# Sinkhorn's sums as small fp32 products on TensorE, and eight low halves of weights made by VectorE

## The edit

The sum over a token's experts and the sum over tokens become products with the plan itself: a transposed copy of the plan (`turned`) times the column scales gives the row sums, the plan times the row scales gives, for each pair of tiles in a half, the column sums, of which the matching ones are picked by `same_tile` and added over partitions by `same_expert`. An iteration has five small fp32 products in place of one, and four small operations on VectorE in place of six wide ones. The first column maximum is made by a transpose and a product, not by GpSimd's reduction over partitions. Two iterations are done ahead of step 3, and no iteration is in the step behind a span's end. The down product is turned round (four products of 128 columns whose result is already by token), so that the eight groups of transposes are left out, and the last expert is mixed straight from PSUM. VectorE makes the eight later low halves in steps 4 to 11. All four up products of the second mixture are made in the function ahead of the last one (`UP_EARLY`), and the numbers and places of the filler products are changed.

```diff
-UP_EARLY = 2
-FIRST_STEP, PACE = 0, (1, 1)
+UP_EARLY = FC
 front:
-                p.keep_running(bank[VALUES], 4)
+                p.keep_running(bank[VALUES], 4 if b < LAST else 14)
 ...
+                p.keep_running(bank[VALUES], 3)
                 pe.wait_ge(S["voT"], 1)
 ...
+                    p.keep_running(bank[OWN_TURN], 6)
                     pe.wait_ge(S["vo"], 1)
 Plan:
+    AHEAD = 2
-            self.nc.gpsimd.partition_all_reduce(self.col_max[:, :], self.col[:, :], P, RMAX).then_inc(self.S["col_maxed"], 1)
+        self.nc.tensor.transpose(self.cols_turned, self.col[:, :], self.p.ident[:, :]).then_inc(S["cols_turned"], 1)
+        self.nc.tensor.matmul(self.col_max, self.p.share[0:E0, :], self.peaks[:, :], start=True, stop=True).then_inc(S["col_maxed"], 1)
-            c.link(v.reciprocal(self.col_scale[:, :], self.total))
-            c.link(v.tensor_tensor(scaled[:], plan[:], self.by_col(self.col_scale), ALU.mult))
-        last = v.tensor_reduce(self.row[:, :], rows[:], AX, ALU.add)
-        c.link(v.reciprocal(self.row_scale[:, :], self.row[:, :]))
-        c.link(v.tensor_tensor(scaled[:], plan[:], self.by_row(self.row_scale), ALU.mult))
-        v.tensor_reduce(self.col[:, :], self.columns(scaled), AX, ALU.add).then_inc(S["col_summed"], 1)
+    def pe_turn(self, pe, span):
+        for h in range(HALVES):
+            last = self.nc.tensor.transpose(self.blocks[:, h * P:(h + 1) * P], self.half(h), self.p.ident[:, :])
+    def pe_rows(self, pe, i):
+        for h in range(HALVES):
+            last = self.nc.tensor.matmul(self.rows[:, h * PER_HALF:(h + 1) * PER_HALF], self.turned[:, h, :], self.col_scale[:, :], start=True, stop=True)
+    def pe_cross(self, pe, i):
+        for h in range(HALVES):
+            last = self.nc.tensor.matmul(self.cross, self.half(h), self.row_scale[:, h * PER_HALF:(h + 1) * PER_HALF], start=(h == 0), stop=(h == HALVES - 1))
+    def pe_fold(self, pe, i):
+            self.nc.tensor.matmul(self.sum, self.p.same_expert[:, :], self.part[:, :], start=True, stop=True).then_inc(S["folded"], 1)
+    def dve_rows(self, c, i):
+        v.reciprocal(self.row_scale[:, :], sums).then_inc(S["rows_scaled"], 1)
+    def dve_columns(self, c, i):
+        gather = v.scalar_tensor_tensor(out=self.own_tile[:, :], in0=self.cross, scalar=1.0, in1=p.same_tile[:, :], op0=ALU.mult, op1=ALU.mult,
+                                        accum_out=self.part[:, :])
+            c.link(v.reciprocal(self.inverse[:, :], self.sum))
+            v.tensor_scalar(self.col_scale[:, :], p.same_tile[:, :], self.inverse[:, 0:1], 1.0 / SHARE, ALU.mult, ALU.mult).then_inc(S["cols_scaled"], 1)
 gated_experts, TensorE:
-                nc.tensor.matmul(bank[Y][:, :], down[:, e, c, :], product[n % RING][:, :], start=(c == 0), stop=(c == FC - 1)).then_inc(S["narrowed"], 1)
+                    last = nc.tensor.matmul(bank[Y][:, of_tile], product[n % RING][:, of_tile], down[:, e, c, :], start=(c == 0 and t == 0),
+                                            stop=(c == FC - 1 and t == TT - 1))
-                    last = nc.tensor.transpose(bank[TURN][:, t * P:(t + 1) * P], yT[:, e, t * P:(t + 1) * P], p.ident[:, :])
-                    p.keep_running(bank[Y], 26)
+                if i is not None and not starts:
+                    plan.pe_rows(pe, i)
 ...
+                widen(n, gate, bank[n % PAIRS_UP * 2])
+                if starts:
+                    plan.pe_turn(pe, plan.span_start[i])
+                elif i is not None:
+                    plan.pe_cross(pe, i)
+                widen(n, up, bank[n % PAIRS_UP * 2 + 1]).then_inc(S["upped"], 1)
+                if starts:
+                    plan.pe_cross(pe, i)
+                elif i is not None:
+                    plan.pe_fold(pe, i)
                 if n >= LAG:
                     narrow(n - LAG)
 ...
+                if plan and n == plan.AHEAD:
+                    p.keep_running(bank[Y], 8)
+                    plan.pe_guarded_total(pe)
+                    p.keep_running(bank[Y], 8)
+                    for i in range(plan.AHEAD):
 ...
+                        plan.pe_cross(pe, i)
+                        p.keep_running(bank[Y], 3)
+                        plan.pe_fold(pe, i)
+                        p.keep_running(bank[Y], 3)
 gated_experts, GpSimd and VectorE:
-                for n in range(SPLIT_EARLY, 2 * E0):
-                    p.split["low"](pool, n)
+                if plan and FC <= n < FC + 2 * E0 - SPLIT_EARLY:
+                    p.split["low"](dve, n - FC + SPLIT_EARLY, v)
+            mix(bank[Y][:, :].rearrange("p (t d) -> p t d", t=TT), E0 - 1)
 latent_attention:
-                        if not attends and g == 2:
-                            p.keep_running(bank[Y], 14)
+                        if not attends and g >= 2:
+                            p.keep_running(bank[Y], 22 if g == 2 else 5)
 ...
+                    if j == 0 and g == 0:
+                        p.keep_running(o, 8)
 output_and_route:
+            p.keep_running(bank[UP[0]], 3)
             pe.wait_ge(S["yc"], 1)
 chosen_experts:
             if by_sign:
+                p.keep_running(bank[SPREAD[0]], 12)
                 count_zeros()
-            up()
-            if by_sign:
                 p.keep_running(bank[SPREAD[0]], 4)
                 turn_taken()
+                p.keep_running(bank[SPREAD[0]], 2)
```

More of the change, by code:

```diff
@@ L677, in __init__ @@
         self.span_start = {int(n) - s: i for i, (n, s) in enumerate(zip(ends, self.SPANS))}
+        self.step_of = [i if i < self.AHEAD else i + 1 + sum(n < i for n in self.span_end) for i in range(self.iterations)]
+        self.at = {n: i for i, n in enumerate(self.step_of)}
+        self.ends_at = {self.step_of[i]: span for i, span in self.span_end.items()}
+        self.started = lambda i: sum(n <= i for n in self.span_start)
+        self.ended = lambda i: sum(n < i for n in self.span_end)
@@ L679, in dve_guarded @@
     def dve_guarded(self, c):
         v, S, la, e, dve = self.nc.vector, self.S, self.p.la, self.e, c.eng
[L682 to L699, removed]
@@ new lines, in dve_guarded @@
+        c.link(v.tensor_reduce(self.row[:, :], la[:], AX, ALU.max))
+        v.tensor_tensor(la[:], la[:], self.by_row(self.row), ALU.subtract).then_inc(S["row_shifted"], 1)
+        dve.wait_ge(S["row_exped"], 1)
+        v.tensor_reduce(self.row[:, :], e[:], AX, ALU.add).then_inc(S["row_summed"], 1)
+        dve.wait_ge(S["row_logged"], 1)
+        c.link(v.tensor_tensor(la[:], la[:], self.by_row(self.row_log), ALU.subtract))
+        v.tensor_reduce(self.col[:, :], self.columns(la), AX, ALU.max).then_inc(S["col_peaked"], 1)
@@ new lines, in dve_guarded @@
+        dve.wait_ge(S["cols_turned"], 1)
+        c.link(v.tensor_reduce(self.peak[:, :], self.cols_turned, AX, ALU.max))
+        v.tensor_scalar(self.peaks[:, :], self.p.ident[0:E0, 0:E0], self.peak[:, 0:1], 1.0 / SHARE, ALU.mult, ALU.mult).then_inc(S["peaks_spread"], 1)
+        dve.wait_ge(S["col_maxed"], 1)
+        v.tensor_tensor(la[:], la[:], self.by_col(self.col_max), ALU.subtract).then_inc(S["col_shifted"], 1)
+        dve.wait_ge(S["col_exped"], 1)
+        v.tensor_reduce(self.col[:, :], self.columns(e), AX, ALU.add).then_inc(S["col_summed"], 1)
@@ L742, in dve_sums @@
+    def dve_rows(self, c, i):
+        v, S = self.nc.vector, self.S
         if i in self.span_start:
-            dve.wait_ge(S["opened"], self.span_start[i] + 1)
-            rows = plan
-        else:
-            dve.wait_ge(S["col_totaled"], self.GUARDED + i)
-            c.link(v.reciprocal(self.col_scale[:, :], self.total))
-            c.link(v.tensor_tensor(scaled[:], plan[:], self.by_col(self.col_scale), ALU.mult))
-            rows = scaled
-        last = v.tensor_reduce(self.row[:, :], rows[:], AX, ALU.add)
+            c.eng.wait_ge(S["opened"], self.span_start[i] + 1)
+            c.link(v.tensor_reduce(self.row[:, :], self.e[:], AX, ALU.add))
+            sums = self.row[:, :]
+        else:
+            c.eng.wait_ge(S["rows_summed"], i + 1 - self.started(i))
+            sums = self.rows
+        v.reciprocal(self.row_scale[:, :], sums).then_inc(S["rows_scaled"], 1)
@@ L789, in weigh @@
             c.link(v.tensor_tensor(out[:], first[k][:], e[:, :, k:k + 1].to_broadcast(shape), ALU.mult))
-        c.link(v.tensor_tensor(mix[:], mix[:], place[:], ALU.add))
+        return v.tensor_tensor(mix[:], mix[:], place[:], ALU.add)
     return prepare, pick, weigh
@@ L831, in _, with widen @@
         def _(pe):
[L832 to L843, removed]
+            def widen(n, matrix, o):
+                e, c = n // FC, n % FC
+                for i, (of_weight, of_token) in enumerate(SPLIT):
+                    last = nc.tensor.matmul(o[:, :], matrix[of_weight][:, e, c * P:(c + 1) * P], p.XT_parts[of_token][:, :],
+                                            start=(i == 0), stop=(i == len(SPLIT) - 1))
+                return last
             def narrow(n):
@@ L864, in _ @@
```

(85 more changed lines are left out.)

185 lines of the change are left out of this document (88 added, 97 removed).

## What the kernel has to compute

```python
def _sinkhorn(cost, n_iters=20, epsilon=0.05):
    la = cost / epsilon                                   # 4096 tokens x 8 experts
    for _ in range(n_iters):
        la = la - logsumexp(la, axis=-1, keepdims=True)   # each token over its experts
        la = la - logsumexp(la, axis=-2, keepdims=True)   # each expert over all tokens
    return jnp.exp(la)
pi = _sinkhorn(-(xf @ gate_W.T))
_, top_idx = top_k(pi, 2)
y = einsum('enf,edf->end', silu(g) * u, W_down)           # g, u: xf by W_gate, W_up; 8 experts of 512
out = sum over k of y[top_idx[:, k], n] * pi[n, k]
# second mixture: scores = softmax(x @ wg + bg); top 2; each expert keeps 256 tokens
# h = gelu(xg @ w1 + b1); out = h @ w2 + b2; layer norm of x + outs
```

## Where the time went without the edit

| what | before |
|---|---|
| time, median of 3 runs | 338.76 us (338.28 to 339.68) |
| profiled execution, its time | 339.95 us |
| its span, slowest core (7) | 338.4 us, granted clock 0.898 |
| its span, the other cores | 325.8 to 332.0 us, granted clock 0.927 to 0.952 |
| TensorE / VectorE / ScalarE / GpSimd busy | 82% / 66% / 36% / 22% |
| experts' steps, core 7 | from 99.95 us; the last down product's busy time ends at 208.77 |
| mix of the last expert, core 7 | 210.22 to 211.35 us |
| VectorE in 110 to 150 us, core 7 | 36.10 of 40 us |
| granted clock in 112 to 128 us | core 7 0.57; core 0 and 6 0.87; the others 0.91 to 1.00 |
| waits of TensorE for the column sums (`plan_col`) | 13.3 us in 17 waits |
| an iteration's six operations on VectorE, mean ns | 200, 510, 420, 353, 491, 626 |

### One profiled run, no edit

How to read it: one execution, slowest core, us unless ns; L and a number is a source line. 1 busy time by engine, 2 the same in 40 slices (tenths; PEclk the granted TensorE clock), 3 DMA queues, 4 the chain that set the end, 5 groups by cost and what they waited for, 6 DMA issues and landing times. The chain is left out here.

```text
span 338.4 us, 4329 instructions; the slowest of 8 cores (325.8 to 338.4 us)
## 1 busy us (share of the span) xinstructions
PE 279.0 (82%) x1431; PEld 189.2 (56%) x1431; DVE 221.7 (66%) x619; ACT 121.0 (36%) x224; POOL 75.2 (22%) x96
## 2 busy tenths in 40 slices
PE   8966988999968697879799999797888998884950
PEld 3534988999844454545456764454555564442450
DVE  3885452589983988989877654595996561056350
ACT  1570153244421325342544223211125547713400
POOL 2450061334700570000000000048541111102020
PEclk9997985579999659999999999899897999998785
DMA  6877799000000000000000000027767000000001
GB/s 188 209 229 152 202 320 326 23 0 1 2 0 1 0 2 1 0 0 0 2 0 1 0 2 1 0 74 167 160 162 187 3 2 4 1 2 0 0 1 39
DMA packets 15693, 20.83 MB, mean 62 GB/s; under 512 B 3600, under 2 KB 9888, under 8 KB 15664
## 3 DMA queue, kind: packets, MB, share of 16 engines
q1 hardware_dynamic: 14880, 19.37, 21.6%
q10 hardware_dynamic: 784, 1.11, 1.5%
HBM read 13.86 MB, written 0.26 MB: 42 GB/s over the span
## 5 line engine op out<-in xcount | busy, mean ns | idle before, releaser
L90 PE MATMUL bank<-ballast 128*128 128x512 bf16 x158 | 40.9, 412 | 1.4 <-POOL ballast L181 1.4
L841 PE MATMUL bank<-XT_high,own_w_high 128*128 128x512 f32 x64 | 36.4, 569 | 3.2 <-PEq L161 3.2
L903 ACT ACTIVATE own_ffn_silu<-bank 128x512 f32<-128x512 f32 x32 | 18.7, 597 | 47.0 <-PE bank L841 47.0
L851 PE MATMUL bank<-own_ffn_product,own_w_raw 128*128 128x512 f32 x64 | 35.0, 635 | 0.2 <-ACT Z L897 0.2
L1366 DVE TENSOR_REDUCE own_la_latent_peak<-bank 128x1 f32<-128x512 f32 (+3 forms) x44 | 26.8, 638 | 11.4 <-PE bank L1213 10.9
L964 DVE TENSOR_TENSOR own_ffn_product<-own_ffn_silu,bank 128x512 f32<-128x512 f32 x32 | 21.7, 681 | 11.4 <-DVE XB L951 5.7
L1325 ACT ACTIVATE own_la_prob<-bank 128x512 f32<-128x512 f32 (+1 forms) x44 | 23.2, 559 | 16.1 <-PE bank L1235 10.5
L90 PEld LDWEIGHTS bank<-ballast 128*128 128x128 bf16 x158 | 16.5, 106 | 21.4 <-issue 7.2
L841 PE MATMUL bank<-XT_high,own_w_low 128*128 128x512 f32 x64 | 26.6, 416 | 0.0
L841 PE MATMUL bank<-XT_low,own_w_high 128*128 128x512 f32 x64 | 26.4, 413 | 0.0
L1129 POOL TENSOR_TENSOR own_la_parts<-own_la_kr,own_la_parts 128x512 fp32r<-128x512 f32 x2 | 2.5, 1274 | 100.6 <-ACT own_la_parts L1338 100.6
(11 more groups left out here) (326 smaller groups left out, 602.2 us busy)
## 6 DMA issues: line engine op xcount, KB each, us to landing
own_w_raw<-in_ffn_w SPq DMA_DIRECT2D x8, 768.0 KB, 14.2
own_la_stack<-own_la_parts SPq DMA_DIRECT2D x20, 128.0 KB, 2.5
own_la_stack<-Z SPq DMA_DIRECT2D x20, 128.0 KB, 2.4
X<-in_x SPq DMA_DIRECT2D x8, 256.0 KB, 7.1
w_wk<-in_wk SPq DMA_DIRECT2D x1, 512.0 KB, 7.7
w_wqT<-in_wqT SPq DMA_DIRECT2D x1, 512.0 KB, 7.5
w_wv<-in_wv SPq DMA_DIRECT2D x1, 512.0 KB, 6.4
w_wo<-in_wo SPq DMA_DIRECT2D x1, 512.0 KB, 6.7
```

Of the source, the lines that this page charges most:

```text
L90: self.nc.tensor.matmul(bank[:, :], self.ballast[:, 0:P], self.ballast[:, :], start=True, stop=True)
L841: last = nc.tensor.matmul(o[:, :], matrix[of_weight][:, e, c * P:(c + 1) * P], p.XT_parts[of_token][:, :], start=(i == 0), stop=(i == len( ...
L851: nc.tensor.matmul(bank[Y][:, :], down[:, e, c, :], product[n % RING][:, :], start=(c == 0), stop=(c == FC - 1)).then_inc(S["narrowed"], 1)
L903: a(silu[n % 2][:, :], bank[n % PAIRS_UP * 2][:, :], ACT.Silu).then_inc(S["silued"], 1)
```

## Expected

The prediction took VectorE to bound the experts' steps with a Sinkhorn iteration before, and TensorE after. Its terms summed as 338.8 - 4 - 3.5 - 1.5 = 329.8 us; it predicted 330 us, 8 times in 10 between 322 and 337.

## On the chip

Change in run time: +2.4%.

| | before | after |
|---|---|---|
| time, median of 4 runs | 338.52 us (338.24 to 339.68) | 346.95 us (345.19 to 347.37) |
| ratio, 95% interval | | 1.024 (1.018 to 1.030) |
| profiled execution, its time | 339.95 us | 346.64 us |
| spans of the cores in it | 325.8 to 338.4 us | 333.9 to 344.8 us |

A forecast was written before the change was run, and what follows sets the result against it.

The forecast's parts named there:

- What bounds the stage: Experts' steps with a Sinkhorn iteration: VectorE bounds before, busy 36.1 of 40 us; TensorE becomes the limit after.
- The price of the sums on TensorE: Experts' steps with sums: five small fp32 products add 1.1 us, giving 3.35 us, 0.2 us more than before.
- Turning the down product round: Experts' down products: the turned form costs nothing.
- I take off 3 us for waits at the spans' ends.: Experts' stage: 3 us allowed for waits at the spans' ends, leaving a stage gain of 4 us.
- 29 steps, three down products and 17 iterations: Experts' stage from step 3, about 115 us: 2.24, 0.9 and 1.1 us each, 87 us without waits, to about 203.
- the strongest way to the other side: TensorE-bound experts' steps: five at half the clock add 16 us, about 345 us; slower by over 0.5% had chance 0.06.
- the expected gain of the stage: Experts and Sinkhorn: 4 us gained after the allowance for waits, including 1.4 us from the mix straight from PSUM.
- The end of the kernel: Last part: early up products hide under the routing, giving 3.5 us; a faster clock in the last products gives 1.5.
- The fillers elsewhere: Filler products in the other parts of the kernel: they cost and return about 1 us.

## Afterwards

### Why the prediction was wrong

The forecast was 330 us, in a range of 322 to 337; the kernel took 346.95, beside 338.52 before.

**What bounds the stage.** The forecast had VectorE bound a step with a Sinkhorn iteration before, and TensorE after. Right. Before, such a step took 3.14 us and TensorE waited in it for VectorE; after, TensorE was busy 31.86 of 32.50 us between two falls of its clock.

**The price of the sums on TensorE.** Right. The forecast put five small fp32 products at 1.1 us, and a step with sums at 3.35 us; at the full clock they take 1.14 and 3.42 us. A product with 1 or 16 columns costs TensorE as much as one with 128: one took 0.22 us, where the four down products of 128 columns took 0.89 us, and in all of them one load of 128 columns of weights follows the other after 0.11 us. The Trainium skill, page "TensorE: Matmul & The Clock Gate", section "LDWEIGHTS (loading the stationary operand)", says that a load's time goes by the columns of the stationary operand; the trace agrees as far as it goes, as all of these loads have 128 columns and take the same time. Turning the down product round, put at nothing, cost 0.04 us per step (2.28 us in place of 2.24).

**"I take off 3 us for waits at the spans' ends."** This step failed first. The forecast's terms from step 3 to the last down product were 29 steps, three down products and 17 iterations, which add up to 86.4 us (it said 87 and ended at 203 us, where 115 and 86.4 make 201.4; exact sums would have moved the forecast 2 us further off), plus those 3; the stretch needed 106.5 us on a typical core, and 97.6 with no fall of the clock at all. ScalarE runs in order, and behind each absorption but the last (the fold of the scales back into `la` at a span's end) stands a copy that must wait for transposes in a later step, then a table load, and only then the take of a finished expert, which frees the bank for the next expert's down products. TensorE waited 1.87 us for that take at two spans' starts, and 3.1 us behind the last absorption. In a core that never left the full clock there, with filler products put into the first two waits, steps 7 and 19 took 6.4 us against 3.42 for an ordinary step with sums, step 13 took 4.4, and step 23 took 5.6 against 2.28: 10.3 us of waits and placement where the forecast had 3. The row sums also wait for VectorE, 0.62 us at each span's start. I should have written out ScalarE's queue between two spans.

**The clock.** The forecast's sum has no term for a fall of TensorE's clock. It named it as the strongest way to the other side, "five steps at half the clock add 16 us", priced near 345 us, and gave 0.06 to any slower outcome. The fall came, and this was the gravest misjudgement; but the forecast gave as its reason that the steps were now bound by TensorE, and the trigger was the waits. That its price came near the measured 346.95 us is in part luck. On all eight cores the granted clock fell to 1.2 GHz right behind the 1.87 us waits of steps 7 and 19 and stayed there for 6.8 to 20.5 us. With these waits filled by filler products, the second fall vanished on all eight cores and the first on five, and the mean of the eight cores took 330.5 us in place of 339.1 (the slowest 340.1 in place of 346.95, by the ratios to before not clear of noise). One core with no fall had an experts' stage of 120.9 us; the changed kernel's have 131.7 on the mean core. So the falls cost 10.8 us: 8.3 in steps 7 to 21, 1.2 behind the 3.1 us wait in steps 22 to 24, and 1.3 in the first three steps, ahead of any wait for a take. The Trainium skill, page "TensorE: Matmul & The Clock Gate", section "HAM oscillation — how this bites in real kernels", says that waits between groups of matmuls bring the array back to half its clock and that the next group then starts slow. These traces agree in that, but where the waits of the page's example last some 3 to 5 us, single ones of 1.87 us sufficed here, and in one case two of 0.49 and 0.62.

**What made it expensive.** Not foreseen at all: how long the clock stays down. With each of the small products replaced by a filler of 512 columns of the same duration and the same waits, the clock came back in 3.4 us each time, and steps 7 to 21 took 57.3 us on the mean core, against 63.9 in the changed kernel and 55.6 with no fall. With the small products in place and the take of a finished expert moved ahead on ScalarE, two cores stayed at half the clock for 27 us and came up only in a step without sums, one of them shown busy in 27.00 of 27.00 us, though three others were back in 3.4 us. A step with sums takes 6.4 us there in place of 3.4.

**Where the expected gain of the stage went.** Even without long falls there was none. With the take moved ahead, six of eight cores had a stage of 117.9 to 119.4 us, where before had 116.0 to 118.2. What VectorE gave back was spent on 1.14 us of TensorE in each iteration and on waits at the spans' starts, one of them 1.3 us long.

**The end of the kernel.** Right. The forecast had 3.5 us from the up products made early and 1.5 from the clock; the part from the output projection on took 34.1 us in place of 39.7 on the mean core, 5.6 less. How the 5.6 us divide between the two was not measured. **The fillers elsewhere**, put at about nothing, went with 2.8 us less in the front and 1.9 more in the attention, in one profile each.

**The main cause.** With the experts' stage put back as before and all else left changed, the kernel took 327.35 us, 0.975 of before, where the changed kernel took 1.024 of it. The new Sinkhorn and its stage so cost some 17 us on the slowest core and 15 on the mean core, and the rest of the change gained 8 and 7. Of the 14.6 us that the stage grew by on the mean core, 10.8 are falls of TensorE's clock. Of these, 9.5 came behind waits that ScalarE's order made, and the small products drew them out: with wide ones in their place, steps 7 to 21 were 6.6 us shorter. The remaining 4 us are those waits themselves, net of what VectorE gave back. What sets how long a fall lasts from core to core, 3.4 us on one and 17 on another from the same step on, in the kernel with the filled waits, stays open, and so does which property of the small products matters, their few columns or their type.

### What to carry to other kernels

Before work is moved onto TensorE, write out the queues of the engines that feed it at each irregular step, not only the length of a regular one: a take that frees a bank must not stand behind something that waits for TensorE itself. A small fp32 product takes full time by its weight loads, 0.22 us here, and in this kernel a clock that had fallen behind a wait could stay down among such products for up to 27 us. Where a wait can't be removed, fill it, and look at each core afterwards: it removed 13 of 16 falls here, not all. When new waits of TensorE stand in a schedule, a fall of its clock belongs in the forecast's sum and not in its tail.

### What the runs showed of the hardware

- TensorE at half its clock with no gap in its work: busy 13.00 of 13.00 us at a granted clock of 0.50, in steps whose products of 1 to 16 columns fill a third of the time. The same schedule on another core of the same execution had 1.00.
- Two waits of 0.49 and 0.62 us, 1.7 us of work apart, were enough for a fall on two of eight cores, and the same waits did nothing on the others; waits of 1.25 and 0.62 us, later in the same execution, did nothing on the six that came to them.
- The slowest of eight cores sets the time, so a fall on one or two cores can cost as much as one on eight: with six cores at 320 to 327 us, one at 340.0 made the time 341.6.
